# Expert panels cut to the first weights and bias, with the second weights and biases read in place

### Which function is being tuned?

```python
xn = _layernorm(x)
logits = xn @ Wr.T + br
topk_vals, topk_idx = jax.lax.top_k(logits, 2)
topk_w = softmax(topk_vals)
for e in range(8):
    cw = sum(topk_w * (topk_idx == e), axis=-1)
    y = gelu(xn @ W1[e].T + b1[e]) @ W2[e].T + b2[e]
    out = out + cw[:, None] * y
# layer norm of out + xn, added to x and to a 16-head attention over xn (512 tokens, 4 batches)
```

### What was edited?

The weights are laid out as first weights, first bias, second weights, second bias. A panel slot holds only the first 516 columns (WIDE). TensorE reads the owner into a register of its own for each tile and takes the second weights from `panels` at that address; VectorE does the same for the second bias. A slot is free again when the Gelu of its tile is done, not when its second bias was added. The reload of the tokens over `panels` now waits until the last bias was added. The layout of `places`, which shares the memory of the slots, stays.

```diff
+WIDE = F + FC
...
-        panel = shared[:, 8 * UNIT - 4 * PANEL:8 * UNIT].rearrange("p (a w) -> p a w", a=4)
+        panel = shared[:, 8 * UNIT - 4 * WIDE:8 * UNIT].rearrange("p (a w) -> p a w", a=4)
...
-            sp.wait_ge(panel_ready, WORK)
+            sp.wait_ge(y_read, WORK)
             sp.dma_start(x_again, x_tiles).then_inc(x_back, 16)
...
             def narrow(i):
+                e = pe.value_load(owner[0:1, i:i + 1], min_val=0, max_val=EXPERTS - 1)
                 pe.wait_ge(hidden_ready, i + 1)
...
                 for c in range(FC):
-                    last = nc.tensor.matmul(ps[:, Y_BANKS[i % 2], 0:D], hidden_of(i)[:, c, :], panel[:, i % 4, F + c * D:F + (c + 1) * D],
+                    last = nc.tensor.matmul(ps[:, Y_BANKS[i % 2], 0:D], hidden_of(i)[:, c, :],
+                                            panels[:, bass.ds(e, 1), WIDE + c * D:WIDE + (c + 1) * D],
                                             start=(c == 0), stop=(c == FC - 1))
...
+            pe.wait_ge(owners_ready, 1)
             for n in range(WORK + 1):
...
-                nc.scalar.copy(panel[:, i:i + 1, :], panels[:, bass.ds(e, 1), :]).then_inc(panel_ready, 1)
+                nc.scalar.copy(panel[:, i:i + 1, :], panels[:, bass.ds(e, 1), 0:WIDE]).then_inc(panel_ready, 1)
...
-                                                bias=panel[:, i % 4, 2 * F + D + c:2 * F + D + c + 1])
+                                                bias=panel[:, i % 4, F + c:F + c + 1])
...
                 if i >= 4:
-                    v.wait_ge(y_read, i - 3)
+                    v.wait_ge(hidden_ready, i - 3)
...
-                nc.vector.tensor_copy(panel[:, i % 4:i % 4 + 1, :], panels[:, bass.ds(e, 1), :]).then_inc(panel_ready, 1)
+                nc.vector.tensor_copy(panel[:, i % 4:i % 4 + 1, :], panels[:, bass.ds(e, 1), 0:WIDE]).then_inc(panel_ready, 1)
...
             def add_bias(i):
+                e = v.value_load(owner[0:1, i:i + 1], min_val=0, max_val=EXPERTS - 1)
                 v.wait_ge(y_psum, i + 1)
...
-                nc.vector.tensor_tensor(y_rows[:, i // 2 % 2, i % 2, :], ps[:, Y_BANKS[i % 2], 0:D], panel[:, i % 4, 2 * F:2 * F + D],
-                                        ALU.add).then_inc(y_read, 1)
+                nc.vector.tensor_tensor(y_rows[:, i // 2 % 2, i % 2:i % 2 + 1, :], ps[:, Y_BANKS[i % 2], 0:D].unsqueeze(1),
+                                        panels[:, bass.ds(e, 1), PANEL - D:PANEL], ALU.add).then_inc(y_read, 1)
```

More of the change, by code:

```diff
@@ L190, in build @@
         stacked_words = stacked[:].rearrange("p b a j s -> p b (a j s)").bitcast(fp32)
-        places = panel.rearrange("p a w -> p (a w)").bitcast(bf16)
+        places = shared[:, 8 * UNIT - 4 * PANEL:8 * UNIT].bitcast(bf16)
         lane_hot = places[:, 0:TOP * TILES * P].rearrange("p (c l k) -> p c l k", l=P, k=2)
@@ L1474 @@
             w1.transpose(2, 0, 1),
+            b1.reshape(EXPERTS, FC, P).transpose(2, 0, 1),
             w2.reshape(EXPERTS, D, FC, P).transpose(3, 0, 2, 1).reshape(P, EXPERTS, FC * D),
-            np.broadcast_to(b2[None], (P, EXPERTS, D)),
-            b1.reshape(EXPERTS, FC, P).transpose(2, 0, 1)], axis=2),
+            np.broadcast_to(b2[None], (P, EXPERTS, D))], axis=2),
         "decay": np.exp(np.float32(-0.01 * 0.01) * np.abs(at[:, None] - at[None, :])),
```

### What did one profiled run look like?

One profiled execution on the slowest core, in us unless ns is written; L12 is line 12 of the kernel. 1 busy time (PEld: TensorE's weight loads), 2 busy tenths in 40 slices (PEclk: granted clock), 3 DMA queues, 4 the chain that ended last, 5 costly groups with the idle time before them and its releaser, 6 DMA issues.

```text
span 239.3 us, 4978 instructions
## 1 busy us (share of the span) xinstructions
PE 218.7 (91%) x1656; PEld 118.8 (50%) x1656; DVE 175.7 (73%) x408; ACT 195.5 (82%) x372; POOL 187.6 (78%) x201
## 2 busy tenths in 40 slices
PE   8989699999999999998999899999998999999971
PEld 3945579998999999984321111111111132131211
DVE  1778757868888687785667868677788786878653
ACT  2496789866666666678999899999999999999950
POOL 7660488898888766895999999999899999999700
PEclk9979999999999999999999999999999999999997
DMA  6998015681337746614960136611466001001011
GB/s 189 458 409 370 32 42 198 226 300 50 86 96 216 180 120 150 172 48 130 266 146 22 32 102 182 170 51 29 118 191 161 27 0 48 0 0 48 1 44 51
DMA packets 18765, 30.88 MB, mean 129 GB/s; under 512 B 3104, under 2 KB 15296, under 8 KB 18480
## 3 DMA queue, kind: packets, MB, share of 16 engines
q1 hardware_dynamic: 16128, 25.61, 32.8%
q0 software_dynamic: 2272, 4.66, 8.3%
q10 hardware_dynamic: 336, 0.25, 0.4%
HBM read 13.27 MB, written 4.65 MB: 75 GB/s over the span
## 4 chain that ended last, share of the span: by engine, by line
PE 50%; ACT 23%; issue 9%; DVE 9%; DMA 5%; POOL 2%; SPq 0%; POOLq 0%; DVEq 0%
ACT shared L1062 23%; PE ps L780 13%; PE ps L769 13%; PE ps L863 8%; PE ps L837 5%; DMA shared<-xn_scr,source_i 3%; DVE ps L1324 2%; PE ps L758 2%; DMA x_sb<-x_tiles 2%; DVE qT_sb L1341 2%; PE ps L874 2%; PE ps L680 1%; PE ps L700 1%; POOL x_sb L354 1%; PE ps L635 1%
## 5 line engine op out<-in xcount | busy, mean ns | idle before, releaser
L1062 ACT ACTIVATE shared<-ps 128x1024 f32<-128x1024 f32 x128 | 119.0, 1077 | 3.3 <-DVE ps L1324 2.9
L1324 DVE TENSOR_TENSOR ps<-ps,mend_sb 128x256 f32<-128x256 f32 (+1 forms) x128 | 69.5, 561 | 29.2 <-PE ps L837 27.5
L863 PE MATMUL ps<-shared,v_sb 128*18 128x512 f32 x512 | 67.4, 598 | 0.6 <-ACT shared L1062 0.6
L409 POOL DMA_INDIRECT shared<-xn_scr,source_i x39 | 48.1, 1234 | 23.2 <-DVE source_i L1163 10.2
L1025 ACT ACTIVATE shared<-ps,shared 128x128 f32<-128x128 f32 x156 | 44.5, 368 | 19.2 <-PE ps L769 18.2
L837 PE MATMUL ps<-stacked 64*128 64x512 bf16 x256 | 49.2, 386 | 8.8 <-ACT shared L1062 4.0
L837 PEld LDWEIGHTS ps<-stacked 64*128 64x128 bf16 x256 | 12.2, 93 | 77.3 <-ACT shared L1062 72.0
L1181 DVE COPY shared<-panels 128x1156 f32 x37 | 33.1, 898 | 12.2 <-DVE y_rows L1247 8.4
L769 PE MATMUL ps<-shared 128*128 128x128 f32 x312 | 41.4, 276 | 0.5 <-issue 0.5
L780 PE MATMUL ps<-shared 128*128 128x128 f32 x312 | 41.5, 276 | 0.0
L769 PEld LDWEIGHTS ps<-shared 128*128 128x128 f32 x312 | 38.2, 192 | 1.8 <-issue 1.2
(11 more groups left out here) (182 smaller groups left out, 242.0 us busy)
## 6 DMA issues: line engine op xcount, KB each, us to landing
panels<-weights SPq DMA_DIRECT2D x1, 4624.0 KB, 19.2
stacked<-parts SPq DMA_DIRECT2D x36, 128.0 KB, 3.4
stacked<-early SPq DMA_DIRECT2D x36, 128.0 KB
stacked<-stacked SPq DMA_DIRECT2D x4, 768.0 KB
y_scr<-y_rows SPq DMA_DIRECT2D x19, 128.0 KB
x_sb<-x_tiles SPq DMA_DIRECT2D x4, 256.0 KB, 4.7
xn_scr<-x_sb SPq DMA_DIRECT2D x2, 512.0 KB, 8.5
panels<-x_tiles SPq DMA_DIRECT2D x1, 1024.0 KB
```

Of the source, the lines that this page charges most:

```text
L409: nc.gpsimd.indirect_dma_start(x_rows[:, i % X_SLOTS, :], None, xn_scr, bass.IndirectOffsetOnAxis(ap=source_i[:, i:i + 1], axis=0)).then_i ...
L863: last = nc.tensor.matmul(ps[32 * g:32 * g + 2 * VW, out_bank(round), :], v_flat[:, at:at + 2 * VW], probs_fast[:, duo % DUO_SLOTS, g // 2 ...
L1062: nc.scalar.activation(probs_fast[:, duo % DUO_SLOTS, couple, :, :], ps[:, score_bank(n):score_bank(n) + 2, :], ACT.Exp).then_inc(fast_pro ...
L1324: nc.vector.tensor_tensor(both, both, mend_sb[:, mends].unsqueeze(1).to_broadcast([P, 2, mends.stop - mends.start]), ALU.mult).then_inc(fa ...
```

### What were the times without the change?

| what | number |
|---|---|
| profiled execution, span | 239.3 us |
| median of three runs | 241.91 us |
| TensorE busy, whole span | 218.7 us, 91% |
| TensorE busy in 60 to 100 us | 10.00 of each 10.00 us |
| VectorE busy in the four tens from 60 us | 8.84, 8.56, 7.54, 7.49 us |
| successive `narrow` passes start (L780) | 71.96, 73.86, 75.75 us |
| panel copies on VectorE (L1181) | 37, 33.1 us, mean 898 ns |
| TensorE idle before a late token tile | 0.50 us, at 55.51 us |

### What was predicted before the run?

The prediction took TensorE to set the pace in the expert stage, with slack on VectorE. Its sum: 241.91 - 0.5 (panel waits) - 0.1 (late token tile) + 0.1 (first tile) = 241.4 us, range 240.4 to 244.0.

### What happened to the run time?

New time over old: 1.0229, so slower.

The changed kernel takes 247.48 us (median of 4 runs, 246.11 to 249.40) against 242.12 us before (4 runs); the ratio is 1.0229, with a 95% interval of 1.0171 to 1.0288. In later runs beside the experiments the kernel before took 242.0 us (19 runs).

A forecast was written before the change was run, and what follows sets the result against it.

The forecast's parts named there:

- VectorE has slack: Expert stage, about 33 to 110 us: TensorE sets the pace, so shortening VectorE's 37 panel copies gains almost nothing for most tiles.
- The load on TensorE hides: TensorE's queue, per tile: owner load, address arithmetic and address steps, 0.65 to 1.3 us, mostly hide inside 1.89 us.
- 0.1 us charged for the first tile: TensorE's added load and address work at the first tile, where the queue has just been stopped: costs 0.1 us.
- the last two tiles: End of the expert stage: TensorE's added load and address work was charged nothing for these tiles.
- Half the copy removes 0.5 us of waiting: TensorE's waits of 0.29 us before the first VectorE panel pass and 0.20 us before the last `widen` vanish: 0.5 us.
- late token tile near 55 us: Expert stage, 0.5 us idle: GpSimd, beside fewer and shorter VectorE copies, may bring it forward; a fifth counted, 0.1 us.
- The strongest way to slower: TensorE's address steps and load do not fit before the array: about 0.2 us in each of 39 tiles, 249 us; slower 0.27.

### Why was the prediction wrong?

It forecast 241.4 us, within 240.4 to 244.0, and gave slower a chance of 0.27. The kernel took 247.48 us, against 242.12 before.

**The main cause is the register load of the owner that VectorE does ahead of each bias addition.** Put alone into the kernel before, with its value unused, it made that kernel take 247.89 us, 2.4% more. Taken out of the changed kernel, by using the register of the panel copy again, it brought that kernel to 242.13 us, level with the kernel before.

**"VectorE has slack."** This is the step that failed. The forecast took it that VectorE has time to spare throughout the expert stage. Its busy share in the page before, 8.84 of 10 us between 60 and 70 us, looks like that, but register loads are not counted as busy. In the stretch of the norm tests (VectorE's checks on the size of the attention's queries and keys) five tiles of the kernel before look like this (start, length, in brackets idle before):

```profile
57.05 0.29 DVE L1247 TENSOR_TENSOR y_rows<-ps,shared 128x128 f32<-128x128 f32 x1
57.80 0.76 DVE L1181 COPY shared<-panels 128x1156 f32 x1 [0.46 <-DVE y_rows L1247]
...
59.94 0.76 DVE L1181 COPY shared<-panels 128x1156 f32 x1 [0.46 <-DVE y_rows L1247]
...
64.03 0.77 DVE L1181 COPY shared<-panels 128x1156 f32 x1 [0.46 <-DVE y_rows L1247]
...
66.88 0.28 DVE L1247 TENSOR_TENSOR y_rows<-ps,shared 128x128 f32<-128x128 f32 x1
```

The three pauses shown are all that the view has between these two bias additions, and in each stands the copy's own register load; in none did VectorE wait for TensorE. It needed 1.97 us per tile where TensorE needed 1.89, so there was no slack in this stretch. With the change it needed 2.65; about two thirds of the growth is idle time, and the rest comes with two copies of 1.94 and 2.08 us that ended 0.3 us behind GpSimd work. A load with its arithmetic takes about 0.31 + 0.18 us in the queue. Two of the three operations of a norm test are followed by a wait for their own end; there the queue stood still, the load came behind the wait, and 0.7 to 0.8 us passed from that end to the bias addition. Over the stage, 18 copies of the kernel before had up to 0.8 us of idle time behind a bias addition, 8.4 us in all, with their own load in it. The slack was real further on: between 72 and 108 us TensorE did not pause with the change either. It was missing again at the last panel, for which TensorE waited 0.93 us (0.20 before).

**The added load on VectorE was not in the sum.** The prediction priced the load on TensorE's queue alone (0.65 to 1.3 us per tile) and did not price the same load on VectorE, though the diff shows both. On VectorE it cost 247.48 - 242.13 = 5.35 us.

**"The load on TensorE hides."** Right for tiles in the steady run: with the second bias back in the slot and VectorE's second load left out, but TensorE's load and read in place kept, the kernel took 242.69 us, a ratio of 0.9993 to the kernel before, and TensorE had no pause between 50 and 100 us. Its queue runs ahead there: in the changed kernel the load for the `narrow` that began at 81.61 us began at 80.03 us. The 0.1 us charged for the first tile did not show. Once, behind a late token tile, the load took 0.99 us and TensorE paused 0.45 us. Wrong for the last two tiles, for which nothing was charged: behind the branch into the attention stage TensorE pauses 0.24 and 0.56 us in the changed kernel, and not at all there in the kernels in which it does not load the owner.

**"Half the copy removes 0.5 us of waiting."** Half right. The 0.29 us in front of the first VectorE panel are gone with copies of 516 or 644 columns; with 1,028 columns 0.23 us stayed. The 0.20 us in front of the last `widen` stay (0.23 and 0.45 us in the two variants where VectorE loads the owner once per tile), since that copy is long for another reason: it runs beside GpSimd, 1.32 us at 516 columns, 1.16 us at 644, 1.29 us at 1,156. The 0.50 us in front of the late token tile near 55 us, of which a fifth was counted, are gone as well, but that the shorter copies did it is not shown: with VectorE's load alone added and the copies as long as before, the pause there was 0.09 us, and other variants had a late token tile at 39 us (0.40) or 43 us (0.82).

**The strongest way to slower** named TensorE's queue and 249 us. The time was near by luck, the engine wrong.

So the shorter copies saved 0.29 us of pauses, and perhaps the 0.50 us of the late token tile. TensorE's load took 0.8 us back at the last two tiles, which fits that the change without VectorE's second load is no faster than the kernel before. VectorE's second load cost the rest.

### What carries over to other kernels?

An engine's busy share leaves out the register loads in its instruction queue: before a register load goes onto an engine, compare its time per tile, waits and loads included, with that of the engine that sets the pace, and see which wait stands in front of the load. A register that was already loaded for the same tile can be kept and used again some tiles later; here that alone decided between 242 and 247 us. The same load cost nothing measurable on TensorE, whose queue ran ahead (ratio 0.9993, 0.9960 to 1.0026), but showed there too right behind a branch.

### What was not expected of the hardware?

The copies shrank by 55% in columns (1,156 to 516) but by 24% in mean time (898 to 681 ns). The median copy fell by 42%, as the two lines show (durations are min/median/max), first the kernel after, then the kernel before:

```profile
L1188 DVE COPY shared<-panels x37: 411/447/2076, 34.3 to 108.9; 128x516 f32 x37
```

```profile
L1181 DVE COPY shared<-panels x37: 752/765/2020, 33.7 to 103.6; 128x1156 f32 x37
```

The mean lies above the median by 37 x 0.234 = 8.7 us in all after the change, and by 37 x 0.133 = 4.9 us before. The long copies end with GpSimd (POOL) work: after the change each of the ten copies of 0.78 us or more ended 0.3 us behind the end of a GpSimd operation. The copy that started at 58.41 us and took 1.94 us ended 0.3 us after GpSimd's second operation did (60.05 us), as the timeline of GpSimd in the kernel after shows:

```profile
57.93 0.94 POOL L412 DMA_INDIRECT shared<-xn_scr,source_i  x1 [0.91 <-PE ps L761]
58.89 1.16 POOL L387 TENSOR_TENSOR folded<-folded,parts 128x512 f32<-128x512 f32 x1
```

The Trainium skill, SBUF — State Buffer, Terms, says that VectorE and GpSimd share a port pair whose holder blocks the other for the whole instruction. This copy, more than four times as long as the median one and done 0.3 us behind GpSimd, agrees with that. Not every GpSimd operation holds a copy up so long: one of 0.43 us at 93.22 us lay wholly inside a GpSimd gather (DMA_INDIRECT, 92.91 to 93.85 us). The long copies made single tiles late, but they are not the cause of the loss: the kernel before with the load alone has copies of the old length and mean and loses as much, and the change with one load per tile has copies just as long and loses nothing.
